# Attention's low parts in the last stage: from GpSimd to VectorE

**Profile.** The page is one execution under the profiler, slowest core; times in us unless marked ns, Lnnn a source line. Parts: engine busy times, 40 slices in busy tenths (PEclk is TensorE's granted clock), DMA queues, the critical chain, the costliest instruction groups (busy, mean ns, idle before and its releaser), DMA issues.

```text
span 3030.5 us, 77019 instructions
## 1 busy us (share of the span) xinstructions
PE 2961.0 (98%) x32460; PEld 1381.3 (46%) x32460; DVE 2779.8 (92%) x2013; ACT 2731.9 (90%) x3499; POOL 431.5 (14%) x579
## 2 busy tenths in 40 slices
PE   7999999999999999999999999999999999998999
PEld 6888333333333333333333333333333333335887
DVE  5674899999999999999999999999999999997754
ACT  5655999999999999999999999999999999994555
POOL 2222011111111111111111111111111111113220
PEclk9999999999999999999999999999999999999999
DMA  8889332242234223422342234223422333234532
GB/s 300 305 316 354 98 57 46 55 124 55 49 54 125 52 54 54 124 50 55 55 124 51 51 60 124 49 52 60 124 48 54 60 58 108 53 56 140 155 102 74
DMA packets 144319, 301.79 MB, mean 100 GB/s; under 512 B 19672, under 2 KB 116400, under 8 KB 142960
## 3 DMA queue, kind: packets, MB, share of 16 engines
q1 hardware_dynamic: 119568, 207.72, 19.8%
q0 software_dynamic: 24416, 89.28, 18.1%
HBM read 117.43 MB, written 103.80 MB: 73 GB/s over the span
## 4 chain that ended last, share of the span: by engine, by line
ACT 50%; issue 26%; PE 14%; DVE 8%; DMA 1%; POOL 1%; ACTq 0%; SPq 0%; DVEq 0%; POOLq 0%
ACT b_prob L1537 50%; DVE b_other L1378 3%; DVE b_total L1378 2%; PE c_bank L264 2%; PE c_bank L266 2%; PE c_bank L265 2%; DVE b_total L1374 1%; PE a_bank L264 1%; PE b_scores L1348 1%; POOL a_xn_low L549 1%; PE a_bank L266 1%; PE a_bank L265 1%; PE c_bank L932 1%; PE c_bank L886 1%; PE c_bank L896 1%
## 5 line engine op out<-in xcount | busy, mean ns | idle before, releaser
L1537 ACT ACTIVATE b_prob<-b_scores 128x448 f32<-128x448 f32 (+1 forms) x2800 | 2380.8, 918 | 12.5 <-DMA v_scratch<-a_v_st 7.8
L1329 PE MATMUL b_out<-b_prob,b_v_st 128*32 128x448 f32 x11200 | 1341.8, 551 | 0.8 <-ACT b_att L1384 0.7
L1319 PE MATMUL b_scores<-b_q_st,b_k_st 32*128 32x448 f32 x16800 | 1236.8, 395 | 9.7 <-ACT b_prob L1537 5.0
L1319 PEld LDWEIGHTS b_scores<-b_q_st,b_k_st 32*128 32x128 f32 x16800 | 695.2, 183 | 1051.0 <-ACT b_prob L1537 929.9
L1378 DVE TENSOR_TENSOR b_other<-b_other,b_prob 128x1792 f32<-128x1792 f32 x560 | 1130.3, 2018 | 6.3 <-DVE b_total L1378 0.5
L1378 DVE TENSOR_TENSOR b_total<-b_total,b_prob 128x1792 f32<-128x1792 f32 x560 | 1128.3, 2015 | 0.0
L1329 PEld LDWEIGHTS b_out<-b_prob,b_v_st 128*32 128x32 f32 x11200 | 227.5, 108 | 438.4 <-issue 428.3
L1672 POOL DMA_DIRECT2D b_total<-b_prob x55 | 46.7, 849 | 1197.6 <-ACT b_prob L1537 1116.2
L991 ACT ACTIVATE c_fg<-c_bank,c_bias_fg 32x224 f32<-32x224 f32 x112 | 49.3, 440 | 99.2 <-PE c_bank L896 97.1
L609 DVE SCALAR_TENSOR_TENSOR a_parts<-a_bank,a_parts 128x448 fp32r<-128x448 f32 x112 | 69.8, 624 | 63.7 <-ACT a_parts L505 63.7
L1696 POOL DMA_DIRECT2D b_inv<-inv_scratch x216 | 107.8, 504 | 116.2 <-DMA inv_scratch<-b_inv_few 112.7
(11 more groups left out here) (143 smaller groups left out, 2002.1 us busy)
## 6 DMA issues: line engine op xcount, KB each, us to landing
b_total<-b_other POOLq DMA_DIRECT2D x55, 896.0 KB, 7.1
q_scratch<-a_parts SPq DMA_DIRECT2D x56, 448.0 KB, 7.6
k_scratch<-a_parts SPq DMA_DIRECT2D x56, 448.0 KB, 7.2
b_q_st<-q_scratch SPq DMA_DIRECT2D x56, 448.0 KB, 3.4
b_total<-b_prob POOLq DMA_DIRECT2D x55, 448.0 KB, 6.6
a_x_in<-in_x SPq DMA_DIRECT2D x28, 448.0 KB, 7.8
xT_scratch<-a_xT SPq DMA_DIRECT2D x4, 3136.0 KB, 10.3
att_scratch<-b_att SPq DMA_DIRECT2D x56, 224.0 KB, 1.9
```

Source lines behind the costliest of these rows:

```text
L1319: last = nc.tensor.matmul(scores[:, bank_of(side, h), 0:CW], k_st[g][ks][rows, cols], q_st[rows, slot, qs, :], start=n == 0, stop=n == len ...
L1329: last = nc.tensor.matmul(out_ps[h * HD:(h + 1) * HD, 0:CW], v_st[g][:, kt, h * HD:(h + 1) * HD], prob[:, ring, h, :], start=kt == 0, stop ...
L1537: nc.scalar.activation(prob[0:m, n % RING, to, :], scores[0:m, of, 0:CW], ACT.Exp, bias=-SHIFT) \
```

**Old kernel.**

| what | before |
|---|---|
| time, median of 3 | 3035.45 us |
| the profiled execution's own time | 3033.48 us |
| its span | 3030.5 us |
| PE busy | 2961.0 us (98%) |
| DVE busy | 2779.8 us (92%) |
| ACT busy | 2731.9 us (90%) |
| POOL busy | 431.5 us (14%) |
| PE busy in 2760 to 2800 us | 31.00 of 40.00 us |
| PE busy in 2860 to 2880 us | 20.00 of 20.00 us |
| DVE busy in 2860 to 2880 us | 11.96 of 20.00 us |

**Task.**

```python
# layer 0: attention over all 3136 tokens, 8 heads of 32
x = x + attention(gn(x), w_qkv, w_proj)
# layer 1: attention along a row of 56 tokens, with a sigmoid for the softmax
v = gn(x)
f, g, h = v @ Wf + bf, v @ Wg + bg, v @ Wh + bh
x = x + sigmoid(f @ g.T) @ h
```

**Modification.** The subtraction that forms the low part of attention's tile moves from GpSimd's program to VectorE's. On VectorE it stands in step s just before tile s is added, for tile s + 1; the first three (tiles 2 to 4) stand among the first three additions. GpSimd keeps the inverse roots of the group norm's statistics.

```diff
-    att_split_high, att_split = sem("att_split_high", "ACT"), sem("att_split", "POOL")
+    att_split_high, att_split = sem("att_split_high", "ACT"), sem("att_split", "DVE")
...
     def gpsimd(pool):
-        def split_att(n):
-            part = (n - WHOLE) % SPLITS
-            pool.wait_ge(att_split_high, START + n - WHOLE + 1)
-            nc.gpsimd.tensor_tensor(att_low[part][:], att[:, n % AR], att_high[part][:].bitcast(F32),
-                                    ALU.subtract).then_inc(att_split, 1)
-
...
         def rest():
-            split_att(WHOLE)
             for s in range(N + BEHIND):
                 b = after_last(s, 2)
                 if b is not None:
                     gn[b % 2].rstd(pool, b // 2)
-                if WHOLE < s + 1 < N:
-                    split_att(s + 1)
...
+        def split_att(n):
+            part = (n - WHOLE) % SPLITS
+            dve.wait_ge(att_split_high, START + n - WHOLE + 1)
+            v.tensor_tensor(att_low[part][:], att[:, n % AR], att_high[part][:].bitcast(F32),
+                            ALU.subtract).then_inc(att_split, 1)
...
         def first():
+            split_att(WHOLE)
             for n in range(FIRST):
                 add_residual(n)
+                if n:
+                    split_att(WHOLE + n)
...
                 if b is not None:
                     gn[b % 2].spread(dve, b // 2)
+                if WHOLE + FIRST <= s + 1 < N:
+                    split_att(s + 1)
                 if FIRST <= s < N:
                     add_residual(s)
```

**Effect.** About level: a run takes 0.38% more time than it did.

| | before | after |
|---|---|---|
| median of 6 runs each | 3032.36 us (3031.55 to 3035.54) | 3044.51 us (3043.54 to 3046.42) |
| ratio | | 1.0038, 95% interval 1.0025 to 1.0051 |
| profiled execution, its span | 3033.48, 3030.5 us | 3045.92, 3044.2 us |
| the stage's start (first multiplication of tile 0) | 2745.83 us | 2743.36 us |
| DVE busy, POOL busy | 2779.8, 431.5 us | 2805.6, 372.6 us |

The kernel became 12.2 us slower by the medians. (Three more runs of the kernel before, made beside the changed one, took its median from 3035.45 to 3032.36 us.) The spans of the profiled pair differ by 13.7 us, all of it in the last stage: that stage starts 2.5 us earlier after the change, so in this pair it is itself 16.2 us longer.

The account below looks back on a forecast made before the run. TensorE was taken to set the last stage's pace once the pipeline is full; the fill and two h-bank waits added 3.3 + 2.6 + 2.5 = 8.4 us, less about 1 us given back: 3043.0 us, range 3038.0 to 3047.5.

Parts of the forecast that it names:

- a full pipeline carries the subtraction for nothing: Last stage, full steps: one round over VectorE and ScalarE estimated at 8.4 us, under the 8.9 us step, so no cost.
- VectorE's first normalizing comes 3.9 us later, and TensorE 3.3: Fill: four subtractions delay the first normalizing about 3.9 us; GpSimd's 2.1 us becoming 1.0, about 3.3 us remain.
- the bank of the product h: Two inversions of 2.93 us: VectorE over 7 us late frees the bank late, so h waits another 2.6 and 2.5 us.
- VectorE gets about 1 us back without GpSimd beside it: VectorE's work in the last stage: without GpSimd running beside it, it may give back about 1 us.

**Why the prediction was right, and where it missed.**

Forecast were 3043 us and a slower kernel; measured were 3044.5 us and 12.2 us more than before. The forecast counted 7.6 us from a median of before that later runs put 3.1 us lower, so the size of the loss was 4.6 us short. That the time came within 1.5 us is in part luck, as the high median of before made up for most of that.

The main cause: while the pipeline of the last stage fills, and at two inversions of row sums shortly after, VectorE has little idle time and TensorE waits for its results, so subtractions of 1.1 us added there make TensorE late too. With only the tiles from 17 on subtracted by VectorE, in the full pipeline, the time was that of before (3034.1 against 3032.9 us, ratio 1.0004, interval 0.9994 to 1.0014); with all of them it was 3044.5 us. In the profiled pair the delay is 2.6 us in the fill, 5.0 us at the two inversions, and 5.4 us at the first image end behind them, where the statistics of a full image are averaged.

- The forecast said that a full pipeline carries the subtraction for nothing: right but for 0.2 us at one image end. One round of work that goes from VectorE to ScalarE and back was put at 8.4 us and measured 8.53, in steps of 8.9.
- It said that VectorE's first normalizing comes 3.9 us later, and TensorE 3.3: too high. Normalizing began 40.70 us after the stage's start before and 43.22 after, 2.5 us later. The 2.94 us gap ahead of the fourth tile's addition took in the subtraction that stands in front of it (it became 1.24), so three subtractions and not four told, less the small waits for TensorE that they filled: the aggregate of the first statistics came 1.58 us later. The other 0.9 us came from TensorE: the averaging and the projection of the next tile, from 2777.86 us on, ran wholly at 0.38 us a multiplication, where before the first ones, from 2778.76 us on, still took 0.2 us (granted clock 0.50 against 0.63 in these stretches). TensorE's products f and g of the first tile began 3.3 us later and those of the second 2.6, as a wait of 0.71 us for GpSimd's subtraction between them was gone.
- It said that the bank of the product h, which VectorE empties when it adds the bias, comes free too late by about 2.6 and 2.5 us at the two inversions. The wait is there and the steps were 2.4 and 2.6 us, but the close agreement is in part luck. At the first inversion VectorE was 6.0 us late and not over 7 (61.86 us from the stage's start before, 67.89 after). The half of the bank that TensorE needs first had been free before the change from 2808.4 us on, so with 0.1 us for the handover 1.6 us ahead of its use at 2810.07, and not a little over 1. That leaves 6.0 - 1.6 - 2.6 = 1.8 us, and the two waits measured 1.76 and 2.06 us; most of the rest of each step came in the multiplications behind the wait. With inversions and multiplies left out the changed kernel had neither wait and took 3037.9 us, and the old kernel did not gain from leaving them out (3034.2 against 3032.9 us).
- It said that VectorE gets about 1 us back without GpSimd beside it: wrong. Adding took 616 ns in both, statistics 601 ns in both, the bias addition 681 and 678 ns. What was slowed when both ran was GpSimd: its first subtraction, beside VectorE's additions of attention's sums, took 5.96 us where the next took 2.07, and those additions took 2.02 us as always. The Trainium skill's page "SBUF — State Buffer", section "SBUF: two separate sides", says that a VectorE operation with two inputs in SBUF and a GpSimd operation that reads SBUF contend for a shared pair of ports, which one of them holds for a whole instruction while the other is blocked. The trace agrees with a block: the subtraction began at 2745.94 us and ended at 2751.90, 2.0 us after the last two of those additions, which ran from 2745.98 to 2749.94 without a gap.
- The step that failed is the missing term: the sum ended with h's bank, as if lateness that does not touch that bank were free until the pipeline is full. At an image end TensorE's averaging of the means waits for the sigmoid, which ScalarE does behind its cast of the normalized tile, which waits for VectorE. That wait was 1.66 us before and 4.92 after (in both profiled executions of the changed kernel), 3.3 us more, and with what follows in the next point the first image end behind the inversions cost 5.4 us. The forecast's sum was 3.3 + 2.6 + 2.5 less 1 given back, 7.4 us; the trace shows 13.2 without the last image end, of which 5.6 us are at two image ends that the sum left out, 1.0 us was not given back, and the fill was 0.7 us less. With the sigmoid ahead of the cast the changed kernel's wait was again 1.66 us, now for VectorE's aggregate, and its time 3035.1 us; the same order made the old kernel faster too, by 4.3 us, so not all of the 9.4 us it gave back belong to the longer wait. Half of the longer wait is the inversions' (3.28 us without them). The trace of before had shown the wait, three times 1.66 us, the largest in total of those in the last stage that TensorE's multiplications owe to a named engine; I had read past it.
- Behind the wait of 4.92 us TensorE ran its next projection at half clock, which cost another 2 us in the profiled pair. That these belong to the change is not shown: the changed kernel with the sigmoid first lost 1.5 us to the clock there behind a wait of 1.66 us, and the old kernel without its inversions 1.6 us behind the same 1.66.
- The 3.0 us at the last image end of the profiled pair are no effect of the change: the wait is 1.66 us in both, and in another run of the changed kernel the step is 0.

**What to carry to other kernels.**

Where work moves to an engine that has free time on average, look for the places where that engine runs with no idle time, the fill of the pipeline above all, and follow its lateness until it is caught up: here a round of 8.5 us in a step of 8.9 needs two to three steps for each microsecond. Look too at what waits for that engine through a second one; an order on ScalarE that cost 1.7 us a time when all was punctual cost 4.9 when VectorE was late. Moving only the subtractions of the full pipeline (from tile 17 on) cost nothing that the times show (ratio 1.0004, interval 0.9994 to 1.0014), and the better order of ScalarE alone made the kernel before 4.3 us faster (ratio 0.9987, interval 0.9977 to 0.9996).

**What the runs showed of the hardware.**

Of two equal waits of TensorE one may bring the clock down and the other not. At the last image end TensorE is idle for 1.66 us in both traces. In the kernel before (last three columns: granted clock, DMA share, GB/s):

```profile
2962.00:2967.00 5.00, 3.34 (x38) 2.70 (x35) 1.65 (x5) 3.59 (x7) 0.00 (x0) 1.00 0.06 18
2967.00:2972.00 5.00, 5.00 (x63) 3.97 (x62) 2.21 (x5) 1.80 (x5) 0.69 (x1) 1.00 0.26 77
```

In the kernel after:

```profile
2973.00:2978.00 5.00, 3.34 (x27) 2.79 (x20) 1.67 (x5) 3.32 (x7) 0.00 (x0) 0.73 0.11 35
2978.00:2983.00 5.00, 5.00 (x29) 4.95 (x29) 0.12 (x2) 0.00 (x0) 0.00 (x0) 0.58 0.20 60
```

At 0.73 and 0.58 the step took 3.0 us longer. The same 1.66 us were followed by no loss in the kernel after when run again, and by 1.6 and 1.5 us (first and last image ends, granted clock 0.78 and 0.66) in the old kernel without inversions. The Trainium skill's page "TensorE: Matmul & The Clock Gate", section "What's actually happening", says that the block that sets the clock watches the array on a beat of its own, which the kernel's start does not reset, so that the moment of a change shifts from run to run. The traces agree with it, and it would fit the spread of the old kernel's own runs, 3029.07 to 3040.15 us in 31 of them, though no run here takes that spread apart.
